# Attention score tiles as 64-row halves in two lanes of heads, with seven PSUM banks in one planned pool

### What is the reference?

```python
def attention(x, W_dq, W_uq, W_dkv, W_uk, W_uv, W_o):    # T, C = 2048, 128, N_HEAD = 16
    k_eff = (W_dq.T @ W_uq.T @ W_uk).reshape(nh, hs, n_kvl)
    v_eff = jnp.transpose((W_uv.T @ W_o.T).reshape(n_kvl, nh, hs), (1, 0, 2))
    c_kv = x @ W_dkv.T
    q = (x @ W_dq.T @ W_uq.T).reshape(B, T, nh, hs)
    q_lat = jnp.einsum('bqhd,hdl->bhql', q, k_eff)
    attn = jnp.einsum('bhql,bkl->bhqk', q_lat, c_kv) / sqrt(hs)
    attn = softmax(jnp.where(causal, attn, -jnp.inf))
    y_lat = jnp.einsum('bhqk,bkl->bhql', attn, c_kv)
    return jnp.einsum('bhql,hld->bqhd', y_lat, v_eff)

x = layernorm(x + attention(x, ...))
gate, idx = top_k(softmax(x @ w_router), 2)     # dispatch by position, capacity 80
h = relu(einsum('egch,ehf->egcf', expert_in, wi))
expert_out = einsum('egcf,efh->egch', h, wo)
out = layernorm(x + combine(expert_out, gate))
```

### Which lines change?

The 16 heads are put into two lanes of 8. For lane 0 the 72 product rows lie in contraction rows 0 to 71 and the two rows of the maximum at 126 and 127; for lane 1 the products lie in 56 to 127 and the maximum in 0 and 1. Of the nine products the one of the lowest parts is the one that falls outside a lane's 64 rows. An item takes the 64 rows of its lane alone, and items are issued in pairs, one of each lane, into two banks. A score tile of a step takes both halves as two accumulating matmuls of 64 rows, ordered so that neighbours in the queue are on different halves; the causal mask's small matmul is split likewise. From step 140 on the score tiles stay 128-row matmuls in the six banks. Seven banks are in one pool whose order comes from a table worked out by a small model of the engines' times. Items are spread by another budget per step. Copies of the parts in DRAM are laid out by block of 512 tokens, and a load brings three turns in one transfer. In the second expert group the matmuls of an expert's hidden layer and of another expert's output are interleaved, with a third hidden buffer.

```diff
@@ -36,17 +36,24 @@
 GROUPS = HEADS // HG
 UNITS = SUPERS * GROUPS
 PARTS = 3
-COPIES = (PARTS + 2, PARTS)
+LANES = 2
+LANE_HEADS = HEADS // LANES
+PAIRS = HG // LANES
+FIRST_ROW = (0, P - PARTS * PARTS * HD)
+K_PARTS = (1, 2, 0, 1, 2, 0)
+Q_PARTS = (2, 0, 1, 2)
+MAX_ROWS = (slice(0, P // 2), slice(P // 2, P))
+MROWS = (P - 2, 0)
+COPIES = (len(K_PARTS), len(Q_PARTS))
 SPLITS = 3
-STORES = (2, 1)
-MROW = 126
+STORES = (2, 2)
 VC = HD + 1
 PRING = 12
 SRING = 3
 AHEAD = 1
 EARLY = 16
 LEAD = 5
-ITEM_WORK = 2400
+ITEM_WORK = 2130
 RUSH, RUSH_WORK = 20, 3000
...
+def place_of(u, h):
+
+    return h // PAIRS * LANE_HEADS + u % GROUPS * PAIRS + h % PAIRS
+
+
+def tile_of(h):
+
+    return LANES * (h % PAIRS) + h // PAIRS
+
+
+def head_of(tile):
+
+    return tile % LANES * PAIRS + tile // LANES
+
+
 def max_items(u):
 
-    return [(qt, h, c) for qt in range(QT) for h in range(HG) for c in range(super_of(u) + 1)]
+    return [(qt, pair + lane * PAIRS, c) for qt in range(QT) for pair in range(PAIRS) for c in range(super_of(u) + 1) for lane in range(LANES)]
...
-        if b > last or work + item_work(i) > limit:
-            b, work = (b - 1, 0)
+        if b > last:
+            b, work = b - 1, 0
+            continue
+        if work + item_work(i) > limit:
+            b, work = b - 1, work - limit
             assert b >= 0
             continue
-        per_step[b].insert(0, i)
-        work += item_work(i)
-        i -= 1
-    return [[row[len(row) * gap // 4:len(row) * (gap + 1) // 4] for gap in range(4)] for row in per_step]
+        per_step[b].insert(0, (i - 1, i))
+        work += 2 * item_work(i)
+        i -= 2
+    rows = []
+    for pairs in per_step:
+        early = (len(pairs) + 1) // 2 if len(pairs) < 3 else len(pairs) // 2
+        rows.append([[i for pair in part for i in pair] for part in (pairs[:early], pairs[early:])])
+    return rows
...
+            ahead = e + 1 if g < MOE_GROUPS - 1 else e + 2
+            if g == MOE_GROUPS - 1 and e == 0:
+                out.append((b + 2, "expert_h", (g, 1)))
+            if ahead < EXPERTS:
+                out.append((b + 3 + 2 * e, "expert_h", (g, ahead)))
             out.append((b + 2 + 2 * e + (g == MOE_GROUPS - 1), "expert_o", (g, e)))
...
-ROUND = (SRING, SRING + 1, SRING + 2, 7)
-
-
-def round_of_banks():
-
-    first = ITEMS_BEFORE[AHEAD] + EARLY
-    items, turns, follows, user = {}, {}, {}, {}
-    for i in range(first):
-        items[i] = ROUND[i % SRING]
-        follows["item", i] = user.get(items[i])
-        user[items[i]] = ("item", i)
-    order = []
+POOL_BANKS = (0, 1, 2, 3, 4, 5, 7)
+COLUMN, READ_AFTER, FREE_AFTER = 0.417, 205, 70
+VALUES, TURNED = 1068, 400
+
+
+def plan_banks():
+
+    banks, follows, position, clock = {}, {}, {}, {"tensor": 0.0, "scalar": 0.0, "vector": 0.0}
+    user, free = {}, {bank: 0.0 for bank in POOL_BANKS}
+
+    def take(users, width, reader, fixed=None):
+
+        chosen = []
+        for n, who in enumerate(users):
+            bank = fixed[n] if fixed else min((x for x in POOL_BANKS if x not in chosen), key=lambda x: free[x])
+            chosen.append(bank)
+            banks[who], follows[who] = bank, user.get(bank)
+            user[bank] = who
+            position[who] = len(position)
+        clock["tensor"] = max([clock["tensor"]] + [free[bank] for bank in chosen])
+        for bank in chosen:
+            free[bank] = clock["tensor"] + 1e6
+        return chosen
+
+    def read(chosen, costs, reader):
+
+        for bank, cost in zip(chosen, costs):
+            clock[reader] = max(clock[reader], clock["tensor"] + READ_AFTER) + cost
+            free[bank] = clock[reader] + FREE_AFTER
+
+    def item_pair(i, fixed=None):
+
+        _, qt, _, c = ALL_ITEMS[i]
+        full = c < super_of(ALL_ITEMS[i][0])
+        width = QUERIES if full else (qt + 1) * P
+        chosen = take([("item", i), ("item", i + 1)], width, "vector", fixed)
+        clock["tensor"] += COLUMN * width
+        read(chosen, [600 if full else 160 + width * 1.04] * 2, "vector")
+
+    for i in range(0, ITEMS_BEFORE[AHEAD] + EARLY, LANES):
+        item_pair(i, [SRING + (i + lane) % SRING for lane in range(LANES)])
     for b in range(NSTEP + LAG):
-        order += [("item", i) for gap in WOVEN[b] for i in gap] if b < NSTEP else []
-        order += [("turn" if b <= max_step(UNITS - 1) else "last", TURN[x]) for x in TASKS[b] if x[0] in CONSUMER]
-    for n, (kind, i) in enumerate(order):
-        bank = 7 if kind == "last" else ROUND[n % len(ROUND)]
-        if kind == "item":
-            items[i] = bank
-        else:
-            kind, turns[i] = "turn", bank
-        follows[kind, i] = user.get(bank)
-        user[bank] = (kind, i)
-    return items, turns, follows
-
-
-ITEM_BANK, TURN_BANK, FOLLOWS = round_of_banks()
+        if b < NSTEP:
+            clock["tensor"] += VALUES
+            for i in WOVEN[b][0][::LANES]:
+                item_pair(i)
+            width = QUERIES - first_query(*STEPS[b])
+            first = HG * b
+            if b < WIDE:
+                pairs = [take([("exp", first + LANES * pair + lane) for lane in range(LANES)], width, "scalar") for pair in range(PAIRS)]
+                clock["tensor"] += COLUMN * width * PAIRS
+                for chosen in pairs:
+                    clock["tensor"] += COLUMN * width
+                    read(chosen, [110 + width * 0.8] * LANES, "scalar")
+            else:
+                for n in range(first, first + HG):
+                    take([("exp", n)], width, "scalar", [n % (2 * SRING)])
+            for i in WOVEN[b][1][::LANES]:
+                item_pair(i)
+        for x in TASKS[b]:
+            if x[0] in CONSUMER:
+                chosen = take([("turn", TURN[x])], P, CONSUMER[x[0]], [7] if b >= WIDE else None)
+                clock["tensor"] += TURNED
+                read(chosen, [600], CONSUMER[x[0]])
+    order = sorted(position, key=position.get)
+    held = {}
+    for who in order:
+        if follows[who] and follows[who][0] == "turn":
+            later = [i for kind, i in order[position[who]:] if kind == "item"]
+            held[follows[who][1]] = min(later) // LANES * LANES if later else len(ALL_ITEMS)
+    return banks, follows, held
+
+
+BANK, FOLLOWS, TAKEN_BY = plan_banks()
...
-        kT = sb("kT", [P, HEADS, T], BF16)
+        kT = sb("kT", [P, SUPERS, HEADS, QUERIES], BF16)
...
+        hT = [sb(f"hT{i}", [P, FC, CAP]) for i in range(3)]
...
+            if user and user[0] == "exp":
+                eng.wait_ge(exp_done, user[1] + 1)
...
+        def slot_of(n, part):
+
+            return (part + PARTS - 1 - n) % PARTS
+
+        def spare(rows, lane):
+
+            return rows[P // 2:P, 0:LANE_HEADS, :] if lane == 0 else rows[0:P // 2, LANE_HEADS:HEADS, :]
+
+        def load_products(eng, n, i, lane, done, heads):
+
+            lo, hi = lane * LANE_HEADS + heads[0], lane * LANE_HEADS + heads[1]
+            rows = parts_d[n][i].rearrange("b (d h) t -> (b d) (h t)", h=HEADS)
+            first = (lane if n == 0 else 1 - lane) * HD
+            window = rows[first:first + PARTS * HD, lo * QUERIES:hi * QUERIES]
+            turn = HD * HEADS * QUERIES if n == 0 else 0
+            products = bass.AP(tensor=window.tensor, offset=window.offset, ap=[[turn, PARTS], *window.ap])
+            dst = kT[FIRST_ROW[lane]:FIRST_ROW[lane] + PARTS * PARTS * HD, i, lo:hi, :] if n == 0 else (
+                qT[i % 2][FIRST_ROW[lane]:FIRST_ROW[lane] + PARTS * PARTS * HD, lo:hi, :])
+            eng.dma_start(dst, products).then_inc(done, 16)
...
+                for first, part, count in (((0, 0, 3), (3, 0, 3)), ((0, 0, 3), (3, 0, 1)))[n]:
+                    sp.dma_start(parts_d[n][i].rearrange("b c t -> c b t")[:, first:first + count, :],
+                                 split[2 * (i % SPLITS) + n][:, part:part + count, :]).then_inc(parts_out[2 * (i % SPLITS) + n], 16)
...
+            def load_group(g):
+
+                for n in range(2):
+                    for lane in range(LANES):
+                        load_products(sp, n, 0, lane, kq_first[g], (g * PAIRS, (g + 1) * PAIRS))
...
+                    at, bank = n % PRING, BANK["exp", n]
                     if both == 2:
                         nc.scalar.activation(probs[:, at:at + 2, 0:width], ring[:, bank:bank + 2, 0:width], ACT.Exp).then_inc(exp_done, 2)
                     else:
-                        nc.scalar.activation(probs[:, at, 0:width], ring[:, bank, 0:width], ACT.Exp).then_inc(exp_done, 1)
+                        nc.scalar.activation(probs[:, at, 0:width], BANKS[bank][:, 0:width], ACT.Exp).then_inc(exp_done, 1)
...
             def scores_for_max(i):
 
                 u, qt, h, c = ALL_ITEMS[i]
-                s, head = super_of(u), u % GROUPS * HG + h
+                s = super_of(u)
                 if i == ITEMS_BEFORE[u] and s == 0:
-                    pe.wait_ge(kq_first[u], 16 * 2 * PARTS)
+                    pe.wait_ge(kq_first[u], 16 * 2 * LANES)
```

(150 more changed lines are left out.)

101 lines of the change are left out of this document (47 added, 54 removed).

### What does the profiler show before the change?

How to read it: one execution, slowest core, us unless ns; L and a number is a source line. 1 busy time by engine, 2 the same in 40 slices (tenths; PEclk the granted TensorE clock), 3 DMA queues, 4 the chain that set the end, 5 groups by cost and what they waited for, 6 DMA issues and landing times.

```text
span 563.7 us, 10290 instructions
## 1 busy us (share of the span) xinstructions
PE 512.1 (91%) x3429; PEld 218.0 (39%) x3475; DVE 439.1 (78%) x1299; ACT 353.2 (63%) x731; POOL 67.8 (12%) x68
## 2 busy tenths in 40 slices
PE   4969899989999999899999999999999998979990
PEld 2523333333333333234455443333223222236990
DVE  3799999998988989889768779989889862446625
ACT  0614556666767766577757657677777779945233
POOL 9500000000000000171000046000000000002040
PEclk9968999999999999999999999999999999997995
DMA  3367989300000300011000016000000000000024
GB/s 91 110 167 166 259 157 290 67 2 2 2 1 2 86 1 1 12 53 37 2 2 13 2 38 47 6 2 0 2 2 2 1 2 10 19 11 1 12 37 51
DMA packets 26009, 24.88 MB, mean 44 GB/s; under 512 B 3042, under 2 KB 23268, under 8 KB 25956
## 3 DMA queue, kind: packets, MB, share of 16 engines
q1 hardware_dynamic: 21876, 20.42, 14.7%
q0 software_dynamic: 1280, 2.62, 4.1%
q10 hardware_dynamic: 2800, 1.18, 0.8%
HBM read 16.81 MB, written 7.28 MB: 43 GB/s over the span
## 4 chain that ended last, share of the span: by engine, by line
PE 50%; issue 27%; DVE 11%; DMA 5%; ACT 3%; POOL 2%; SPq 1%; POOLq 0%; ACTq 0%; DVEq 0%
PE acc L1222 17%; PE ring L1205 12%; PE ring L1185 10%; PE ms L1185 3%; DVE unused L895 3%; DVE part_max L890 3%; PE ring L1209 2%; ACT probs L746 1%; DMA kT<-parts_k 1%; PE ring L1340 1%; DMA qT<-parts_q 1%; POOL back L664 1%; DMA back<-exp_out,slot_out 1%; SPq L532 1%; PE ring L1334 1%
## 5 line engine op out<-in xcount | busy, mean ns | idle before, releaser
L746 ACT ACTIVATE probs<-ring 128x512 f32<-128x512 f32 (+3 forms) x560 | 268.2, 536 | 126.0 <-PE ring L1209 68.1
L890 DVE TENSOR_REDUCE part_max<-ring 128x1 f32<-128x512 f32 x302 | 200.9, 685 | 31.7 <-PE ring L1185 29.0
L1205 PE MATMUL ring<-qT,kT 128*128 128x512 bf16 (+3 forms) x594 | 196.5, 346 | 4.8 <-ACT probs L746 4.2
L1185 PE MATMUL ring<-kT,qT 126*128 126x512 bf16 (+3 forms) x489 | 169.9, 361 | 9.6 <-DVE part_max L895 3.6
L1222 PE MATMUL acc<-probs,v 128*9 128x512 f32 (+3 forms) x1280 | 146.8, 531 | 1.8 <-ACT yT L757 0.9
L1185 PEld LDWEIGHTS ring<-kT,qT 126*128 126x128 bf16 x489 | 47.2, 98 | 127.7 <-DVE part_max L890 60.4
L895 DVE CUSTOM_DVE_ANT_0 unused<-ring,causal 128x128 bf16<-128x128 f32 (+3 forms) x187 | 87.2, 482 | 6.2 <-PE ring L1185 5.1
L1205 PEld LDWEIGHTS ring<-qT,kT 128*128 128x128 bf16 x640 | 61.3, 98 | 56.3 <-ACT probs L744 15.7
L890 DVE TENSOR_REDUCE part_max<-ms 128x1 f32<-128x512 f32 x82 | 56.1, 685 | 6.4 <-PE ms L1185 5.5
L1209 PE MATMUL ring<-later,ident 128*128 128x128 bf16 x256 | 54.6, 218 | 0.7 <-issue 0.2
L1185 PE MATMUL ms<-kT,qT 126*128 126x512 bf16 (+3 forms) x151 | 52.2, 346 | 3.1 <-DMA qT<-parts_q 1.6
(11 more groups left out here) (196 smaller groups left out, 384.2 us busy)
## 6 DMA issues: line engine op xcount, KB each, us to landing
kT<-parts_k SPq DMA_DIRECT2D x18, 192.0 KB
qT<-parts_q SPq DMA_DIRECT2D x18, 192.0 KB
wi<-in_L_ffn_wi SPq DMA_DIRECT2D x1, 2048.0 KB, 12.3
parts_k<-wi SPq DMA_DIRECT2D x3, 384.0 KB, 4.3
parts_q<-wi SPq DMA_DIRECT2D x3, 384.0 KB, 5.4
kT<-parts_k SPq DMA_DIRECT2D x12, 96.0 KB
qT<-parts_q SPq DMA_DIRECT2D x12, 96.0 KB
x<-in_L_attn_x ACTq DMA_DIRECT2D x4, 256.0 KB, 4.1
```

Of the source, the lines that this page charges most:

```text
L746: nc.scalar.activation(probs[:, at, 0:width], ring[:, bank, 0:width], ACT.Exp).then_inc(exp_done, 1)
L890: nc.vector.tensor_reduce(dst, BANKS[ITEM_BANK[i]][:, :], AX.X, ALU.max).then_inc(sc_used, 1)
L1185: nc.tensor.matmul(BANKS[ITEM_BANK[i]][:, 0:w], qT[s % 2][0:MROW, head, qt * P:(qt + 1) * P], kT[0:MROW, head, c * QUERIES:c * QUERIES + w ...
L1205: ins = nc.tensor.matmul(bank[:, 0:QUERIES - off], kT[:, head, j * P:(j + 1) * P], qT[s % 2][:, head, off:QUERIES], start=True, stop=True, ...
```

### What were the times without the change?

| | |
|---|---|
| time, median of 3 runs | 567.16 us (563.55 to 568.76) |
| the profiled execution: its own time, its span | 565.5 us, 563.7 us |
| TensorE matmul, weight load | 512.1 us (91%), 218.0 us (39%) |
| VectorE | 439.1 us (78%) |
| ScalarE | 353.2 us (63%) |
| GpSimd | 67.8 us (12%) |
| mean granted TensorE clock | 0.971 |

### What did the forecast say?

TensorE was taken to bound the kernel from 80 to 400 us, with VectorE the next limit. VectorE allowed 34 us, less 7 for banks, leaving 27; loads and tail added 3, giving 537 us, from 519 to 556.

### Faster or slower?

Run time went up by 10.1%.

The change made the kernel slower: 624.65 us (623.32 to 625.52) against 566.27 us, a ratio of 1.101 (95% interval 1.097 to 1.106). The profiled execution has a span of 621.6 us.

A forecast was written before the change was run, and what follows sets the result against it.

The forecast's parts named there:

- The larger load transfers gain 3 us with the tail.: Load transfers at the start and interleaved experts of the tail: larger transfers and interleaving put at 3 us gained together.
- A pair of items costs 0.22 us where it cost 0.44; 60 us of TensorE go; some 27 come out.: Items on TensorE: 64-row matmuls run side by side, saving 60 of 120 us; VectorE leaves 27 of that as gain.
- The halves of the step tiles are paid from TensorE's slack: 14 us out of what VectorE doesn't let it use.: Score tiles over 140 steps: waits for first halves, perhaps 0.1 us a step, about 14 us, leaving TensorE 46 us slack.
- VectorE stops the gain at about 95% busy.: Steady part: of some 49 us VectorE idle time to step 140 about 15 stay, so 34 us gained at best.
- The strongest way to the other side, halves that don't run side by side, at 665 us,: Items gain nothing, score tiles double: 0.88 us more in each of 140 steps, about 100 us; slower given 0.12.

### Why was the prediction wrong?

The forecast was 537 us, a gain of 30: 27 in the steady part and 3 from larger transfers and interleaved experts. Measured were 58 us of loss.

**The cause of the outcome.** What came along with the paired items cost more than the pairs gave. Two parts of it were undone one after the other. Putting the loads of products back to three transfers of 24 rows took the kernel from 624.7 to 603.4 us: 21 us. Making the steps' score tiles whole again took it to 585.3: 18 us. These are 39 of the 58 us. The pairs gave 26 to 27 us back: with both items of a pair on the same rows, so that they can't run side by side, the kernel with whole tiles took 612.2 us and not 585.3. That kernel stands 44 us above the kernel before (ratio 1.078), for its order, bank pool, weaving and layout together and for a cost of the whole tiles told next; spreading the order inside a step took 7 off (578.6 us). 44 - 26 + 18 + 21 is 57, near the 58 measured, but only because each of these kernels builds on another; that they add up proves nothing.

**What the whole tiles bring in.** Where 64-row items and 128-row step tiles take turns, each change between them costs TensorE 0.1 us (starts 0.31 to 0.32 us apart, not 0.22). The kernels with whole tiles have 276 to 290 such changes up to 480 us, the one with the order spread 394, the changed kernel 35. By estimate that is 25 us of TensorE's time, and 36 with the order spread, which the changed kernel doesn't pay. So the 18 us are the gain from undoing the halves less what this cost takes back, and up to some 25 of the 44 us may be no cost of the change. How much of it comes out at the end no run shows.

**"The larger load transfers gain 3 us with the tail."** This step failed, with the wrong sign and 21 us. It looked at bytes and at how many transfers there are, not at the form of one. A load whose outermost count is 3 ran at a DMA share of 0.19 to 0.20, three engines' worth of 16, and 63 to 83 GB/s; from 55 to 80 us it moved 75 GB/s, where the kernel before moved 208 at 0.90. The chain of waits held two loads of 23.4 and 14.6 us one behind the other, where the kernel before had 8.0 and 6.4, and TensorE stood idle for 17.8 us until the second had landed. Cutting each load in two by heads, with the outermost count left at 3, changed nothing (625.9 us, share 0.20). By the Trainium skill, page DMA: Bandwidth & Descriptors, section "Why a DMA increments its semaphore by 16 and not by 1", the number of engines must divide the slowest dimension on both sides, and the diff itself then says 3; the share of 0.19 to 0.20 agrees. This could be read before the change was run. The tail's part, from the last unit's copy to the end, was 1.3 us.

**"A pair of items costs 0.22 us where it cost 0.44; 60 us of TensorE go; some 27 come out."** The mechanism was right: two items start at 301.59 us, both, and the next matmul 0.23 us later. TensorE's busy time fell by 50 us through the pairs, not 60. That 26 to 27 us come out, as forecast, is luck: the 27 were worked out from VectorE's idle time up to 95% busy, less 7 us, and from 120 to 400 us VectorE was busy for only 75 to 85%. And the prediction took what the pairs give for what the change gives. The pairs came with a new order, a new pool and a new weaving, and it charged 7 us for pairs that hold two banks and steps that take four, and nothing for the rest. With loads and halves put right the kernel is still 19 us slower than before (585.3 us), gain of the pairs included.

**"The halves of the step tiles are paid from TensorE's slack: 14 us out of what VectorE doesn't let it use."** The halves do run two at a time, 0.22 us for two. The size of the waits was near: 14 us were put down, and weight loads of the step tiles stood idle behind TensorE's own first halves for 18.6 us. The step failed in where it put them. It took TensorE's extra waits to be free, as its sum was to become smaller than VectorE's. They were not: undoing the halves took 18 us off the time. What fits the traces is that a step's four score tiles are what ScalarE waits for, and the values two steps on wait for ScalarE, so that a wait there is passed on: ScalarE's waits for score tiles fell from 171 to 149 us. Which part of the halves it is, the wait between the passes, four banks taken in twos or the doubled mask matmuls, was not tried alone.

**"VectorE stops the gain at about 95% busy."** It stopped at much less. From 200 to 300 us it was busy 84.8 of 100 us after the change and 83.2 before, from 300 to 400 us 74.6 and 84.0. It still holds the kernel up: a read of a full-width item takes 0.685 us, and items wait for banks. Reading half of each full-width maximum took 96 us off VectorE and 29 us off the time, in a kernel in which VectorE was busy for 77 us from 300 to 400. Whether the time that a bank is held or VectorE's load as a whole does it, is open. Splitting the pool of seven banks into three and four cost 18 to 19 us, so this kernel is short of banks.

**The strongest way to the other side, halves that don't run side by side, at 665 us,** was not the way. The kernel came out slower with the halves running side by side. Rivals were sought in the new instruction alone; the parts that moved along with it, a transfer's form and the order of a step, were not priced one by one.

**The start.** With the loads put right and the tiles whole the copy of the second unit's result (one of 16) still comes at 85.0 us, against 75.7 in the kernel before. TensorE was busy less there and its granted clock lower: from 28 to 55 us 13.3 of 27 us at 0.62 against 21.0 at 0.75, and from 55 to 80 us at 0.80 against 1.00. The pairs in three banks explain part of it. With the order spread the first unit comes at 69.3 us, with each item waiting for its own bank alone at 64.8, and in the kernel before at 64.2; with four banks for the first items the second unit comes 3.5 us earlier. At the end these two give 2 to 3 us, within the uncertainty. With the order spread the stretch from the eighth unit to the last is as fast as before (306.9 us, 308.4 before), so what that kernel still loses, 12 us, is lost before the eighth unit. How the items are woven in by pairs and the layout by lanes were not tried alone, and that part stays open.

### What carries over to other kernels?

Read the outermost count of a transfer's pattern before its size: with three turns in one transfer a fifth of the DMA engines' time was used, and three transfers of 24 rows instead took 21 us off. A gain in the busiest engine comes out only as far as the banks and the order of the work let it: 50 us saved on TensorE were 26 at the end, and undoing the halves that feed ScalarE gave 18 us although TensorE had become less busy. Count how often the queue goes from 64-row to 128-row matmuls and back, and look at the starts, as the busy time doesn't show it. When a change brings a new order and a new pool along with its new instruction, price each part as if it were a change of its own.

### What did the runs show of the hardware?

Two 64-row matmuls on different halves of the contraction rows, into different banks, start together (301.59 us) and take the 0.39 us of one; the next start comes 0.23 us later. Halves of step tiles do the same: 0.22 us for two of 512 columns.

Going from a 64-row to a 128-row matmul or back costs TensorE 0.1 us: behind one of 512 columns the next starts 0.32 us later (77 cases) or 0.31 (48 cases), where neighbours of one kind start 0.22 us apart (kernel with whole step tiles, 200 to 460 us). The same gap stands in the kernel before between a 128-row score tile and the 9-column matmuls of the values, 0.31 us (59 cases, 200 to 460 us).

DMA share and rate of loads with the outermost count 3: 0.19 to 0.20 and 63 to 83 GB/s, whether a load was one transfer or two.

TensorE's granted clock fell where it had little to do. In the changed kernel it was 0.98 from 80 to 82 us and 0.50, the lower of its two levels (1.2 GHz), from 82 to 95 us, while TensorE did nothing and waited for a load. The pair of 512-wide items right behind, at 95.17 us, took 0.63 us, where one takes 0.39 at 2.4 GHz. From 28 to 55 us the clock was 0.61 with TensorE busy 9.5 of 27 us, and the form of the loads is not the reason there: with three transfers a load it was 0.59, at 13.0 us busy. With each item waiting for its own bank alone it was 0.75, at 19.8 us busy, and the kernel before had 0.75 and 21.0.
